# Scalars last and the second x without a wait: another order of the loads in a graph layer kernel

## The edit

The two scalars are loaded last. The second x no longer goes into the first one's buffer: it takes the two buffers (`k_nm` and `diag`) that held the raw `w_grav`, and its transfers are issued with no wait, directly behind the chunks of `w_v` and `w_o`; `w_lang` follows them. `w_grav` goes into the first x's buffer, behind the wait for the split of the first x. ScalarE's two Exp of the scalars and VectorE's arithmetic on them move back in their programs.

```diff
-        wg_raw = [k_nm[:].rearrange("p t n -> p (t n)").rearrange("p (c e) -> p c e", e=D),
-                  diag[:].rearrange("p b j n -> p (b j n)").rearrange("p (c e) -> p c e", e=D)]
+        x1_raw = [k_nm[:].rearrange("p t n -> p (t n)").rearrange("p (j f) -> p j f", f=D),
+                  diag[:].rearrange("p b j n -> p (b j n)").rearrange("p (j f) -> p j f", f=D)]
+        wg_raw = [x_raw[:, 2 * half:2 * half + 2] for half in range(2)]
...
             sp.dma_start(bias_b[:], bias.broadcast_to([P, D])).then_inc(bias_loaded, 16)
+            for v in range(2, C):
+                load_wvo(v)
+            for b in range(PAIR):
+                sp.dma_start(x1_raw[b], x_pairs[1][:, tiles_of(b)]).then_inc(x1_loaded[b], 16)
+            sp.dma_start(wl_raw[:], w_lang_c).then_inc(wl_loaded, 16)
+            sp.wait_ge(x0_split_even, PAIR)
+            sp.wait_ge(x0_split_odd, PAIR)
+            for half in range(2):
+                sp.dma_start(wg_raw[half], w_grav_c[:, 2 * half:2 * half + 2]).then_inc(wg_loaded, 16)
             sp.dma_start(scal[:, 0:1], gate.broadcast_to([P, 1])).then_inc(gates_loaded, 16)
             sp.dma_start(scal[:, 1:2], log_sigma.broadcast_to([P, 1])).then_inc(gates_loaded, 16)
-            for v in range(2, C):
-                load_wvo(v)
-            sp.wait_ge(x0_split_even, PAIR)
-            sp.wait_ge(x0_split_odd, PAIR)
-            for b in range(PAIR):
-                sp.dma_start(x_raw[:, tiles_of(b)], x_pairs[1][:, tiles_of(b)]).then_inc(x1_loaded[b], 16)
-            sp.dma_start(wl_raw[:], w_lang_c).then_inc(wl_loaded, 16)
-            for half in range(2):
-                sp.dma_start(wg_raw[half], w_grav_c[:, 2 * half:2 * half + 2]).then_inc(wg_loaded, 16)
...
# ScalarE
-            act.wait_ge(gates_loaded, 32)
-            nc.scalar.activation(scal[:, 2:3], scal[:, 0:1], ACT.Exp, scale=-1.0).then_inc(gates_exp, 1)
-            nc.scalar.activation(scal[:, 3:4], scal[:, 1:2], ACT.Exp).then_inc(gates_exp, 1)
             act.wait_ge(mix_ready, T)
             for b in range(PAIR):
                 act.wait_ge(x1_loaded[b], 16)
-                hi(x_s[0][:, tiles_of(b)], x_raw[:, tiles_of(b)]).then_inc(x1_hi, 1)
+                hi(x_s[0][:, tiles_of(b)], x1_raw[b]).then_inc(x1_hi, 1)
...
                 hi(wvo_s[0][:, c], wvo_raw[:, c]).then_inc(wvo_hi, 1)
+            act.wait_ge(gates_loaded, 32)
+            nc.scalar.activation(scal[:, 2:3], scal[:, 0:1], ACT.Exp, scale=-1.0).then_inc(gates_exp, 1)
+            nc.scalar.activation(scal[:, 3:4], scal[:, 1:2], ACT.Exp).then_inc(gates_exp, 1)
...
# VectorE
             ht_los(0)
 
+            mix_outs(1)
             dve.wait_ge(gates_exp, 2)
...
             dve.wait_ge(gates_step, 7)
-            mix_outs(1)
```

More of the change, by code:

```diff
@@ L312, in _ @@
             pool.wait_ge(x1_hi, 1)
-            lo(x_s[1][:, tiles_of(0)], x_raw[:, tiles_of(0)], x_s[0][:, tiles_of(0)]).then_inc(x1_split, 1)
+            lo(x_s[1][:, tiles_of(0)], x1_raw[0], x_s[0][:, tiles_of(0)]).then_inc(x1_split, 1)
             for half in range(2):
@@ L653, in _ @@
             dve.wait_ge(x1_hi, 2)
-            lo(x_s[1][:, tiles_of(1)], x_raw[:, tiles_of(1)], x_s[0][:, tiles_of(1)]).then_inc(x1_split, 1)
+            lo(x_s[1][:, tiles_of(1)], x1_raw[1], x_s[0][:, tiles_of(1)]).then_inc(x1_split, 1)
             dve.wait_ge(wl_loaded, 16)
```

## What the kernel has to compute

```python
x = layernorm(x + einsum('bnf,nm->bmf', x, adj * adj) + bias)
z_l = x @ W_lang.T;  z_g = x @ W_grav.T;  v = x @ W_V.T
zn  = z_l / max(norm(z_l), 1e-8)
A_l = max(zn @ zn.T, 0) * not_eye
A_g = exp(-max(sq + sq.T - 2 * z_g @ z_g.T, 0) / (2 * exp(log_sigma)**2)) * not_eye
K   = sigmoid(gate) * rows_normed(A_l * adj) + (1 - sigmoid(gate)) * rows_normed(A_g * adj)
x   = layernorm(x + (K @ v) @ W_O.T)
```

## Where the time went without the edit

| what | us |
|---|---|
| time, median of 3 runs | 145.38 (143.16, 160.98, 145.38) |
| span of the profiled execution, slowest core (core 4 to 7 of it: 154.1, 154.4, 143.4, 139.6) | 154.4 |
| spans of cores 0 to 3 in it | 140.0, 140.0, 139.3, 139.3 |
| core 0: first x landed (last tile) | 10.4 |
| core 0: the second x issued | 12.16 |
| core 0: the two scalars issued; issue to landing | 5.75, 6.50; 8.3, 8.6 |
| core 0: `w_v`, `w_o` chunks 2 and 3 taken up by ScalarE | 16.31, 19.03 |
| core 0: `w_lang` issue to landing | 13.10 to 26.53 |
| core 0: first projection on TensorE | 33.92 |

### Its profile

How to read it: one execution, slowest core, us unless ns; L and a number is a source line. 1 busy time by engine, 2 the same in 40 slices (tenths; PEclk the granted TensorE clock), 3 DMA queues, 4 the chain that set the end, 5 groups by cost and what they waited for, 6 DMA issues and landing times.

```text
span 154.4 us, 1801 instructions; the slowest of 8 cores (139.3 to 154.4 us)
## 1 busy us (share of the span) xinstructions
PE 142.5 (92%) x668; PEld 121.5 (79%) x668; DVE 86.6 (56%) x189; ACT 60.6 (39%) x104; POOL 39.8 (26%) x55
## 2 busy tenths in 40 slices
PE   7829996899999999999999999999999999999950
PEld 7316884888888889998888888888999888888950
DVE  0396998999411222362326167116245789678582
ACT  3152665997119211341233241126125321538520
POOL 2071789319980000200060000000003060013511
PEclk9996999699888888888888888888888888888885
DMA  4896999100000000000000000000000000000193
GB/s 137 220 302 206 250 345 250 61 0 2 0 0 2 4 0 0 0 0 0 0 4 0 0 0 0 0 0 4 0 0 0 0 6 0 2 0 0 51 353 140
DMA packets 5161, 9.03 MB, mean 58 GB/s; under 512 B 672, under 2 KB 928, under 8 KB 5152
## 3 DMA queue, kind: packets, MB, share of 16 engines
q1 hardware_dynamic: 5152, 8.92, 18.9%
HBM read 6.82 MB, written 2.10 MB: 58 GB/s over the span
## 4 chain that ended last, share of the span: by engine, by line
PE 78%; POOL 6%; DMA 5%; SPq 4%; DVE 2%; issue 1%; ACT 1%; POOLq 0%; ACTq 0%
PE bank L770 67%; DMA aff<-w_o_t 5%; PE bank L854 4%; PE bank L820 3%; PE bank L801 3%; POOL zl_t_lo L262 2%; POOL ln_rstd L271 2%; SPq L234 1%; SPq L228 1%; POOL ln_nmr L273 1%; POOL zg_t_lo L262 1%; SPq L229 1%; PE bank L848 1%; DVE last_stats L613 1%; ACT h L343 1%
## 5 line engine op out<-in xcount | busy, mean ns | idle before, releaser
L279 POOL TENSOR_TENSOR r_l<-guarded,minus_half 128x4 f32<-128x4 f32 x2 | 2.0, 1006 | 54.4 <-DVE guarded L541 54.4
L488 DVE SCALAR_TENSOR_TENSOR zg_t_lo<-zg_t_hi,bank 128x512 fp32r<-128x512 f32 x8 | 5.5, 688 | 18.1 <-ACT zg_t_hi L354 18.1
L485 DVE TENSOR_TENSOR v_lo<-bank,v_hi 128x512 fp32r<-128x512 f32 (+1 forms) x9 | 5.7, 629 | 13.2 <-ACT v_hi L338 13.2
L338 ACT ACTIVATE v_hi<-bank 128x512 fp32r<-128x512 f32 (+1 forms) x9 | 5.0, 550 | 19.9 <-PE bank L770 19.9
L488 DVE SCALAR_TENSOR_TENSOR zl_t_lo<-zl_t_hi,bank 128x512 fp32r<-128x512 f32 x8 | 5.5, 684 | 12.4 <-ACT zl_t_hi L354 12.4
L354 ACT ACTIVATE zl_t_hi<-bank 128x512 fp32r<-128x512 f32 x8 | 4.8, 598 | 16.6 <-PE bank L770 16.6
L354 ACT ACTIVATE zg_t_hi<-bank 128x512 fp32r<-128x512 f32 x8 | 4.8, 595 | 16.1 <-PE bank L770 16.1
L770 PE MATMUL bank<-zg_t_hi 128*128 128x256 f32 x32 | 8.7, 306 | 0.0
L770 PE MATMUL bank<-zl_t_lo,zl_t_hi 128*128 128x256 f32 x32 | 8.6, 304 | 0.0
L770 PE MATMUL bank<-zg_t_lo,zg_t_hi 128*128 128x256 f32 x32 | 8.6, 305 | 0.0
L770 PE MATMUL bank<-zl_t_hi 128*128 128x256 f32 x32 | 8.6, 304 | 0.0
(11 more groups left out here) (153 smaller groups left out, 425.0 us busy)
## 6 DMA issues: line engine op xcount, KB each, us to landing
y<-w_v SPq DMA_DIRECT2D x4, 256.0 KB, 7.1
aff<-w_o_t SPq DMA_DIRECT2D x4, 256.0 KB, 7.6
x_raw<-x SPq DMA_DIRECT2D x4, 256.0 KB, 6.0
x_raw<-x SPq DMA_DIRECT2D x2, 512.0 KB, 8.0
h<-w_lang_t SPq DMA_DIRECT2D x1, 1024.0 KB, 10.8
out<-y SPq DMA_DIRECT2D x1, 1024.0 KB, 4.8
out<-mixed SPq DMA_DIRECT2D x4, 256.0 KB, 3.0
k_nm<-w_grav_t SPq DMA_DIRECT2D x1, 512.0 KB, 12.6
```

The source lines that it names most:

```text
L338: return nc.scalar.activation(dst, src, ACT.Identity)
L485: return nc.vector.tensor_tensor(dst, src, hi_part.bitcast(F32), ALU.subtract)
L488: return nc.vector.scalar_tensor_tensor(dst, hi_part.bitcast(F32), -2.0, double, ALU.mult, ALU.add)
```

## Forecast, written ahead of the run

Only TensorE's waits before 33.9 us could pay: 2.2 us for normalized h, 1.0 for `w_v`'s low part, 0.9 for h's. Sum -2.2 us of 140, 145.38 x 0.984 = 143.1, a little less if fewer disturbed: 142.8 us, 140.2 to 145.6.

## Measured

The kernel now needs 1.8% more time.

The changed kernel took 145.46 us (median of 20 executions, 144.32 to 147.53), the kernel before 145.28 us (20 executions, 142.09 to 160.98). The ratio is 1.018, with a 95% interval of 1.015 to 1.0209: slower, clear of the noise, though not surely by 2%. This ratio, and the ratios and ranges under Experiments, leave out disturbed executions, and most executions of the kernel before in which one core came late count as disturbed, which is why the plain medians hardly differ.

The account below looks back on a forecast made before the run.

Parts of the forecast that it names:

- The hole from 12 to 14 us is the two scalars': Transfers moved only 41 and 119 GB/s there; the two scalars, next in the queue, were charged with about 1.7 us.
- Both chunks, x and `w_lang` land about 2 us earlier: With the scalars loaded last, the pending `w_v` and `w_o` chunks, second x and `w_lang` arrive about 2 us sooner.
- The wait before the second x is no cause: Second x was issued at 12.2 us, behind chunks landing at 16.3 and 19.0 us, so its wait doesn't make the hole.
- Both the last low part of `w_v` and the second norm come 2 us earlier: From 21.71 (GpSimd) and 25.75 us; TensorE's 1.0 us wait goes, transposing starts near 25.2 us instead of 27.4.
- `w_lang`'s split no longer holds h's low part: VectorE's low part of h, 31.39 to 33.87 us, follows the second mix, which ends 2.2 us earlier.
- -2.2 us of 140: Total gain claimed, 1.6%, with the second mix ending 2.2 us earlier.
- The way to no gain that I named: Queue's own pause makes the hole; 3 MB issued unwaited compete with chunks 2 and 3; 145 to 146 us; no separate chance.

## Afterwards

### Why the prediction of 142.8 us was wrong

The forecast was 1.6% faster; the kernel came out 1.8% slower. The main cause of the slowdown: VectorE's split of `w_lang` (1.23 us for the high part `wl_hi`, 2.29 us for the low part `wl_lo`) runs while GpSimd still makes the second set of norm factors (`ln_rstd`, then `ln_nmr`), from which ScalarE makes the normalized h, and GpSimd can't go on until each of them is over. On the core that set the time these two tiny GpSimd operations of 0.72 and 0.19 us became 2.62 and 2.26 us (about 1 us of it, an estimate, from `x_lo`, VectorE's low part of the second x, which came just before), TensorE waited 5.1 us for h in place of about 2, and its clock was granted at half for some 3 us after that. It doesn't happen on every core, but the slowest core is the time; that at least one of eight had it in each of the 20 executions is read from the spans (every slowest core had 142.6 us or more), as one execution was traced. The proof: one wait that keeps the split behind the norm factors, with no load changed, brought the changed kernel from ratio 1.018 to 0.9972 (0.9941 to 1.0002), each against the kernel before on the same occasion, and core spans of 142 to 150 us from 36 of 160 to 1 of 88. The same wait in the kernel before brought them from 30 of 152 to 3 of 80.

The change brings the two together because it narrows the time between them. Means over the eight cores of one profiled execution each, in us; alone, the two factors need 0.99 us:

| kernel | chunk 3 of `w_v` taken up | `ln_rstd` of the second set begins | split of `w_lang` begins | between |
|---|---|---|---|---|
| before | 18.91 | 23.88 | 26.14 | 2.26 |
| changed | 18.29 | 24.37 | 25.85 | 1.48 |
| scalars last, nothing else | 17.43 | 24.35 | 24.98 | 0.63 |
| second x without a wait, nothing else | 19.38 | 24.83 | 26.42 | 1.59 |

With the scalars moved alone `w_lang` lands earlier and the factors don't; with the second x unwaited alone the factors come later. One execution each says little about the size of either.

The Trainium skill, in SBUF — State Buffer, section "Who interferes with whom", has this as a rule: a VectorE operation in a two-port mode contends with GpSimd, one with two inputs in SBUF contends with a GpSimd operation that reads SBUF, and whoever comes first holds the shared port pair for its whole instruction. The traces agree for the second kind: `wl_lo` and an operation of its form added as a test, with two SBUF inputs each, made GpSimd's `ln_nmr` take 2.26 and 2.20 us in place of 0.19. `wl_hi`, with one input, did it too; it took 1.23 us for as many elements as `wl_lo` did in 2.29, but no run here shows in which mode it ran. That the first to come holds the pair is not what `ln_rstd` shows: on core 6 before it began at 24.84 us, `wl_hi` at 25.31, and `wl_hi` took its usual 1.23 us while `ln_rstd` ended 0.03 us after it. The measurement decides: `wl_hi` held up a small operation that had begun 0.47 us before it. `x_lo` did not: on core 1 before it began 0.43 us behind `ln_rstd`, which still took 0.72 us.

Point by point:

- "The hole from 12 to 14 us is the two scalars'": right. With their loads moved alone, core 0 moved 223 and 311 GB/s there in place of 41 and 119; with only the second x's wait removed it was 9 and 74.
- "Both chunks, x and `w_lang` land about 2 us earlier": so it was on core 0 (chunk 3 at 16.66 in place of 19.03 us, `w_lang` at 24.13 in place of 26.55), but in the mean of the eight cores it was 0.6 and 0.3 us, and on the core that set the time they came at 20.55 and 26.59.
- "The wait before the second x is no cause": right for the hole. But I gave removing it no effect at all, and alone it made executions of 145.35 and 146.00 us, by the same collision; with the split kept behind the factors the ratio was 0.9952 (0.9858 to 1.0046).
- "Both the last low part of `w_v` and the second norm come 2 us earlier": this is the step that failed, in two ways. The factors need VectorE's means of the first mix as well, which no transfer in the change brings forward: with the split kept behind the factors, a core that took up chunk 3 at 17.48 us had GpSimd idle for 1.15 us for them, and the norm's end on the latest core stayed (25.95 against 26.0 us). And the operations were priced at a time of their own, as if GpSimd ran independently of VectorE. The rows before had the sign of it. On core 0 `ln_rstd` took 1.79 us beside `x_lo` on VectorE, on core 1, where `x_lo` came later, 0.72 us (core 0's two lines, then core 1's):

```profile
23.68 1.79 POOL L271 TENSOR_TENSOR ln_rstd<-ln_veps,minus_half 128x2 f32<-128x2 f32 x1
...
23.67 1.23 DVE L485 TENSOR_TENSOR x_lo<-x_raw,x_hi 128x1024 fp32r<-128x1024 f32 x1 [2.77 <-ACT x_hi L338]
```

```profile
24.20 0.72 POOL L271 TENSOR_TENSOR ln_rstd<-ln_veps,minus_half 128x2 f32<-128x2 f32 x1
...
24.63 1.23 DVE L485 TENSOR_TENSOR x_lo<-x_raw,x_hi 128x1024 fp32r<-128x1024 f32 x1 [3.21 <-ACT x_hi L338]
```

- "`w_lang`'s split no longer holds h's low part": it did. On core 0 the split moved forward with the landing (26.55 to 24.13 us), but GpSimd's `x_lo`, its half of the second x's low part, had begun 0.2 us before, and `wl_hi` took 3.25 us in place of 1.23; the low part of h began only when `wl_lo` was over, at 29.62 us, 2.3 us after ScalarE had begun its high part, and TensorE's wait for it was 1.0 us, 0.9 before. And the landing was all that had kept the engines apart: on core 0 before, 0.8 us lay between the end of the norm (25.75) and the landing of `w_lang` (26.55).
- "-2.2 us of 140": right for core 0, which went from 140.0 to 138.0 us (TensorE's waits for h and for `w_v`'s low part fell by 1.5 and 1.0 us, that for h's low part didn't), and worthless for the metric. The sum was read on one core and taken for the slowest of eight. Core 6 of the same execution before, 143.4 us, already had the collision. It was set aside for its lower clock, but its clock was at full until 30 us and fell to 0.51 only after the 3.6 us wait for h.
- The way to no gain that I named (the hole is the queue's own pause, and early transfers compete with chunks 2 and 3) isn't what happened: moving the scalars alone, with nothing issued early, gives the whole loss, ratio 1.0203 (1.0149 to 1.0256). Late transfers do hit single cores: one with its chunk 2 at 19.5 in place of 15 to 18.6 us took 145.2 us without a collision. Whether the early issues make them more frequent is open.
- That 145.46 us lies between my 140.2 and 145.6 is luck: the sum started from 145.38 us, a median that already held executions with a late core, while others of the same kernel took 142 us.

### What to carry to other kernels

Before moving a transfer forward, ask which operation it releases, on which engine, and what that engine's neighbour is doing then: on the path of tiny GpSimd operations a long VectorE operation of 2.3 us cost up to 2.1 us here, though no semaphore connects them. Look at all cores: here a margin between two unconnected events of 1.5 us in the mean of the cores (one execution traced) was lost, by the spans, on at least one of eight in every execution. If the margin can't be kept, one wait can order the two: in the kernel before it took the median of all executions from 146.34 us (19 of them) to 143.56 (10). And a small operation whose length differs between cores (0.19 and 2.26 us) is the sign of a shared resource, which the profile books as busy time of the small operation itself.

### What the runs showed of the hardware

- Two scalars loaded to 128 rows of 4 bytes all but stopped a queue for about 2 us: 41 and 119 GB/s with them in its middle, 223 to 361 GB/s in the same stretches with them last.
- The lockout works both ways: where GpSimd's `x_lo` (2.37 to 2.39 us) had begun up to 0.2 us before, VectorE's `wl_hi` took 3.25 to 3.43 us in place of 1.23. On core 0 after that kept h's low part back, for which TensorE waited 1.0 us.
- The small operation doesn't keep VectorE out by having begun first: `ln_rstd`, begun 0.47 us before `wl_hi`, took 1.73 us in place of 0.72, and `wl_hi` its usual 1.23.
- A wait of TensorE of 5.1 us was followed by a granted clock of 0.50, and 16 transposes of 3.61 us in place of 1.97.
